# Cross-attention of two heads at a time written out period by period, and a key load of three parts in two transfers

## What was changed

The loop over periods is gone: each engine's 34 periods are written out one after the other, with constants for what was counted in registers (SyncE's loop of loads stays). The order of the 50 stacked rows changes: the two rows of the maximum come first, then the leading part twice, then the remainder for the keys; for the queries leading, remainder, leading. So both copies of a head's leading key part stand side by side, and one transfer fills them, which reads its source twice; a head takes two key transfers for three.

```diff
--- before.py
+++ after.py
@@ -171,10 +171,10 @@
 
     def store(sp):
         sp.wait_ge(s_const, 2)
-        sp.dma_start(q_parts[:, 2 * DH:2 * DH + 2, :], zeros[:].bitcast(F32).rearrange("n (r t) -> n r t", r=2)).then_inc(s_store, 16)
+        sp.dma_start(q_parts[:, 0:2, :], zeros[:].bitcast(F32).rearrange("n (r t) -> n r t", r=2)).then_inc(s_store, 16)
         sp.wait_ge(s_hi, 4)
         sp.wait_ge(s_low, 4)
-        for first, part in ((0, 0), (DH, 0), (2 * DH + 2, 1)):
+        for first, part in ((2, 0), (2 + 2 * DH, 0), (2 + DH, 1)):
             for c in range(FC):
                 for b in range(B):
                     dst = q_parts.rearrange("(b c h) r t -> b c h r t", b=B, c=FC)[b, c, :, first:first + DH, :]
@@ -443,7 +443,7 @@
     BUFS, UNITS, RING = 4, 16, 4
     PAIRS_ALL = NH // 2
     LAG_S, LAG_V = UNITS + 4, UNITS + 6
-    ROW = 2 * DH
+    ROW = 0
     with ExitStack() as life:
         def sb(name, shape, dt):
             return life.enter_context(nc.sbuf_tensor(name, shape, dt))
@@ -473,7 +473,7 @@
                  "row", "flag", "s_ready", "exp", "clamp", "pv", "pv_read", "o", "o_div", "o_read")
         s = {n: sem("xa_" + n) for n in names}
         PV_BANK, FLAG_ROW, FLAG_AT, O_AT = 6, 96, 400, 256
-        KQ_DMAS = 8
+        KQ_DMAS = 6
         block = life.enter_context(nc.Block())
 
         def pair(i, r):
@@ -481,13 +481,8 @@
             return p if not isinstance(p, int) or 0 <= p < PAIRS_ALL else None
 
         def periods(engine, period):
-            for r in range(3):
+            for r in range(PAIRS_ALL + 2):
                 period(0, r)
-            with engine.Fori(0, 7) as i:
-                for r in range(3, 3 + BUFS):
-                    period(i, r)
-            for r in range(3, 6):
-                period(7, r)
 
         def of_scores(i, r, jj):
             return (i, r - 1 - (jj < 4), (jj - 4) % UNITS)
@@ -511,9 +506,9 @@
                 wait(sp, s["s_ready"], UNITS * (p - BUFS + 1))
                 for h in range(2):
                     at = 64 * h
-                    sp.dma_start(k_st[b][at:at + DH, :].bitcast(F32), k_parts[0, bass.ds(2 * p + h, 1)]).then_inc(s_kq[b], 16)
-                    sp.dma_start(k_st[b][at + DH:at + 2 * DH, :].bitcast(F32), k_parts[1, bass.ds(2 * p + h, 1)]).then_inc(s_kq[b], 16)
-                    sp.dma_start(k_st[b][at + ROW + 2:at + QROWS, :].bitcast(F32), k_parts[0, bass.ds(2 * p + h, 1)]).then_inc(s_kq[b], 16)
+                    sp.dma_start(k_st[b][at + 2:at + 2 + 2 * DH, :].bitcast(F32),
+                                 k_parts[0:1, 2 * p + h].broadcast_to([2, DH, S])).then_inc(s_kq[b], 16)
+                    sp.dma_start(k_st[b][at + 2 + 2 * DH:at + QROWS, :].bitcast(F32), k_parts[1, bass.ds(2 * p + h, 1)]).then_inc(s_kq[b], 16)
                     sp.dma_start(q_st[b][at:at + QROWS, :].bitcast(F32), q_parts[bass.ds(2 * p + h, 1)]).then_inc(s_kq[b], 16)
                 wait(sp, s["pv"], UNITS * (p - BUFS + 1))
                 sp.dma_start(v_st[b][:], v_heads.rearrange("b h p c w -> p (b h) (c w)")[:, bass.ds(2 * p, 2)]
```

## The computation

```python
q = (query @ Wq + bq).reshape(B, Nq, H, D).transpose(0, 2, 1, 3)
k = (key_value @ Wk + bk).reshape(B, Nkv, H, D).transpose(0, 2, 1, 3)
v = (key_value @ Wv + bv).reshape(B, Nkv, H, D).transpose(0, 2, 1, 3)
attn = jnp.einsum('bhqd,bhkd->bhqk', q, k) * scale
attn = jnp.clip(attn, -CLAMP, CLAMP)
attn = jax.nn.softmax(attn, axis=-1)
attn = jnp.where(jnp.any(jnp.isnan(attn)), jnp.asarray(1.0 / Nkv, attn.dtype), attn)
x = jnp.einsum('bhqk,bhkd->bqhd', attn, v).reshape(B, Nq, Cq)
return x @ Wo + bo
```

## Where the time went without the edit

| what | value |
|---|---|
| median of 3 runs | 1688.29 us (1681.44 to 1699.98) |
| profiled execution | 1686.61 us, span 1684.8 us |
| TensorE busy (matmul) | 1476.5 us, 88% |
| VectorE busy | 1134.3 us, 67% |
| ScalarE busy | 787.1 us, 47% |
| granted TensorE clock, mean | 0.905 of full |
| transfers of keys into k_st | 192 of 256 KB |

### Its profile

One profiled execution on the slowest core, in us unless ns is written; L12 is line 12 of the kernel. 1 busy time (PEld: TensorE's weight loads), 2 busy tenths in 40 slices (PEclk: granted clock), 3 DMA queues, 4 the chain that ended last, 5 costly groups with the idle time before them and its releaser, 6 DMA issues. The chain is left out here.

```text
span 1684.8 us, 33766 instructions
## 1 busy us (share of the span) xinstructions
PE 1476.5 (88%) x12152; PEld 948.5 (56%) x12152; DVE 1134.3 (67%) x1787; ACT 787.1 (47%) x1017; POOL 90.3 (5%) x63
## 2 busy tenths in 40 slices
PE   5698936999898998988989889979497999999999
PEld 4587822444343443444434344445375899999998
DVE  7466647888586785877858778726376655555554
ACT  2233311777476574766747667732272322222221
POOL 3122241000000000000000000002000000000000
PEclk9899965899698797998979889998699899999999
DMA  4999999767375665656756565003541111110100
GB/s 123 312 337 338 341 246 122 117 96 108 55 97 78 81 99 78 87 76 94 100 76 88 75 88 74 2 8 108 147 108 54 51 51 51 51 51 30 44 25 25
DMA packets 116885, 176.64 MB, mean 105 GB/s; under 512 B 13103, under 2 KB 77500, under 8 KB 113660
## 3 DMA queue, kind: packets, MB, share of 16 engines
q1 hardware_dynamic: 116732, 174.62, 49.8%
HBM read 111.48 MB, written 62.00 MB: 103 GB/s over the span
## 5 line engine op out<-in xcount | busy, mean ns | idle before, releaser
L696 DVE TENSOR_REDUCE mx<-psum 128x2 f32<-128x1024 f32 x512 | 615.2, 1221 | 143.3 <-PE psum L556 125.5
L651 ACT ACTIVATE probs<-psum 128x1024 f32<-128x1024 f32 x512 | 524.2, 1025 | 267.2 <-PE psum L579 261.6
L596 PE MATMUL psum<-probs,v_st 128*17 128x256 f32 x4096 | 355.8, 415 | 24.7 <-DVE spare L771 20.3
L556 PE MATMUL psum<-k_st,q_st 50*128 50x512 f32 x1024 | 246.5, 479 | 74.5 <-ACT pick L642 30.1
L579 PEld LDWEIGHTS psum<-q_st,k_st 50*128 50x128 f32 x2048 | 165.3, 200 | 257.7 <-issue 156.7
L579 PE MATMUL psum<-q_st,k_st 50*128 50x256 f32 x2048 | 276.2, 350 | 11.5 <-DVE mx L696 7.3
L1339 ACT ACTIVATE hid<-psum,b_cur 128x512 f32<-128x512 f32 x128 | 88.3, 690 | 251.7 <-PE psum L1307 234.8
L1319 PEld LDWEIGHTS psum<-w_parts,hid_parts 128*128 128x128 f32 x1536 | 185.4, 192 | 0.6
L1319 PE MATMUL psum<-w_parts,hid_parts 128*128 128x256 f32 x1536 | 185.6, 283 | 0.0
L1307 PE MATMUL psum<-x_parts,w_parts 128*128 128x512 f32 x768 | 180.6, 396 | 0.0
L556 PEld LDWEIGHTS psum<-k_st,q_st 50*128 50x128 f32 x1024 | 107.7, 207 | 108.2 <-issue 40.8
(11 more groups left out here) (164 smaller groups left out, 1467.9 us busy)
## 6 DMA issues: line engine op xcount, KB each, us to landing
k_st<-k_parts SPq DMA_DIRECT2D x192, 256.0 KB
k_parts<-kparts SPq DMA_DIRECT2D x64, 512.0 KB, 5.1
v_heads<-vals SPq DMA_DIRECT2D x16, 1088.0 KB, 8.6
v_st<-v_heads SPq DMA_DIRECT2D x32, 544.0 KB, 13.5
w<-in_e_w SPq DMA_DIRECT2D x16, 1024.0 KB, 5.1
ctx_a<-in_ctxT SPq DMA_DIRECT2D x32, 256.0 KB, 4.7
qk_stacked<-qk_bf SPq DMA_DIRECT2D x24, 256.0 KB
ctx_b<-in_ctxT SPq DMA_DIRECT2D x32, 128.0 KB, 4.6
```

What stands on the lines that cost most here:

```text
L556: mm = pe.matmul(psum[:, m_banks(jj) + h, :], q_st[b][rows, qc * P:qc * P + P], k_st[b][rows, kb * 512:kb * 512 + 512], start=True, stop=True)
L596: mm = pe.matmul(psum[at:at + VW, PV_BANK + of[1] % 2, 0:T], v_st[b][:, h, c * VW:c * VW + VW], probs[:, u % RING, h, k * T:k * T + T], st ...
L651: act.activation(probs[:, u % RING], psum[:, s_banks(jj):s_banks(jj) + 2, :], ACT.Exp).then_inc(s["exp"], 1)
L696: v.tensor_reduce(mx[:, r % 2, jj, :], psum[:, m_banks(jj):m_banks(jj) + 2, :], AX.X, ALU.max).then_inc(s["m_read"], 1)
```

## A guess before measuring

The prediction took TensorE to bound the stage, with VectorE and ScalarE having slack. From 1688 us it took 97 us for six jumps back and added 3 us for new small waits: 1594 us, range 1572 to 1622 us.

## On the chip

Slower: a run takes 2.7% more time than it did.

The kernel became slower: 1738.56 us (1735.16 to 1746.78) against 1694.13 us (1681.44 to 1705.12) for the kernel before on the same chips. The ratio is 1.0272, with a 95% interval of 1.0184 to 1.036. The profiled execution has a span of 1733.4 us and a mean granted clock of 0.894; the span before was 1684.8 us.

What follows compares the result with a forecast made beforehand.

Steps and rivals of the forecast that it cites:

- The step that failed: Key transfer in the load of a pair: same bytes in two DMAs for three, four pairs ahead; no time given.
- the lead of four pairs: Key transfer is made four pairs ahead of use; listed under what should cost little, with no size of its own.
- the loop's six jumps back: Loop around the periods: stalls up to 4.2 us, then half clock; mean 16.2 us a jump, 97 us saved.
- The side named as strongest: Straight stream of 34 periods: 28 periods each lose 16.2 us, about 2045 us; slower by over 1% 0.03.
- the forecast's own working: Loss at a jump from matmuls missing against 422 in 40 us, as (422 - 266) / 422 x 40 = 14.8 us.

## Review

### Why the prediction was wrong

**The main cause.** The merged key transfer (one transfer that fills both copies of a head's leading key part) is confined to two of the 16 DMA engines. The load of a pair of heads then takes 27.1 us, longer than the 22.8 us in which a pair is computed at full clock (measured with the two copies interleaved). TensorE waits for the load in nearly every period (a period is the work on one pair; 36.5 us of waits in 400 us), and its granted clock falls to 0.50 after the wait. With the two copies in two transfers again, and the straight code kept, the kernel took 1600.9 us against 1738.6 us: the merged transfer costs 138 us.

**The step that failed.** The prediction said that the key transfer moves the same bytes in two DMAs for three, four pairs ahead of use, and gave it no time. The bytes are the same, but here the load's time was set by the two engines that carried most of them. The source was written as 2 copies x 16 rows x 4096, the outermost dimension being the two copies. Of a pair's load, about 584 KB then lie on each of the two engines (two transfers of 256 KB for each, and a sixteenth of the rest, if that is spread over all); in 27.1 us that is 22 GB/s for an engine, an estimate from the sizes. Three observations show the two engines: a DMA share down to 0.12 (2/16) at 51 to 52 GB/s; exactly two packets in flight for 69% of the time from 500 to 900 us, and fewer for 0.4% (before, fewer than two for 42%); and small packets that fall by 30 a head where a transfer saved on all engines lets them fall by 16. The Trainium skill says it in "DMA: Bandwidth & Descriptors", sections "Why a DMA increments its semaphore by 16 and not by 1" and "Rules for kernel authors": the number of engines is the largest, up to 16, that divides the outermost dimension of both sides, so a leading broadcast of c copies leaves at most c engines. The trace agrees, with 0.12 of the share; with the 16 rows outermost, still in one transfer that reads its source twice, the share in a load is 1.02 to 1.10 and the kernel took 1591.5 us.

**Why the lead of four pairs did not help.** Loading ahead hides how long one load takes, not a rate that is too low. Each pair takes 27.1 us of the two engines, and TensorE would take one every 22.8 us; once the loads that were made in advance are used up, the load sets the pace. The counter-test is the dose: with the merged transfer for only one head of each pair, the kernel took 1602.3 us, like the one without any. A pair's load then took about 22 us (at least two packets in flight for 97.5% of the time, pairs 22.8 us apart), so it only just fits. That is more than the 17 us that 360 KB would take at the rate above: a 16 KB packet took a median of 0.62 us in the kernel after, where mostly two were in flight, and 2.05 us in the kernel with two transfers, where about 16 were whenever a load ran, so the time does not go by one rate.

**What was right, and hidden.** The forecast was that the loop's six jumps back cost 97 us (each a stall of about 4 us of TensorE and of VectorE, and a stretch at half the clock) and that straight code saves them. With two transfers for the copies, the straight code took 1600.9 us against 1695.2 us with the loop: 94 us. The new order of the rows is in that number too; no run takes it out alone. Its full stretches have 418 to 422 matmuls in 40 us at clock 1.00, and the longest own wait at the maxima is 1.0 us. The Trainium skill, in "Runtime: NRT & Kernel Launch", section "Instruction fetch mechanics", says that a taken branch out of the window of code held stalls until its target is fetched, and that straight code is read ahead. The trace of the kernel before agrees: all six stalls of TensorE at the jumps (3.9 to 4.2 us) begin within 0.3 us of the start of a 16 KB packet on an instruction queue, and without the jumps none is left at the maxima. That the fetch is what holds TensorE is not shown by a run of its own.

**Gains and costs do not add.** With the merged transfer and the loop the kernel took 1731.5 us, with the merged transfer and straight code 1738.6 us. In the kernel before, four looped periods take 107 us, 26.8 us each, just below the 27.1 us of a load, so the loop's stalls fall into the time in which TensorE would wait anyway; with the merged transfer and the loop the pairs are 26.8 us apart as well. What that kernel loses against the one before (1731.5 against 1695.2 us) lies in the start (first scores at 303.2 us against 281.6 us) and, by this reading, in the straight periods ahead of the loop and behind it, which the loop did not slow and the load does. The straight code's gain of 94 us is there only when the load is faster than a period.

**Where the 138 us lie.** By the traces of the kernel after and of the one with two transfers, the time from the first scores to the last is 855.7 us against 742.2 us, so 113.5 us of waits and low clock; and the first scores start at 302.4 us against 281.9 us, so 20.5 us more at the start, where ScalarE, and TensorE behind it, waits for a small constant that lies behind the first loads in the queue (45.1 us against 29.3 us, which is 16 of these 20.5 us).

**The side named as strongest.** The prediction's way to a slower kernel was that the straight stream is not fetched in time, at about 2045 us. The outcome was on the slower side, but not by this mechanism: the kernel after has no such stall from 500 to 900 us, and the branches of VectorE in it cost at most 0.8 us each there. One stall that fits it was seen, of 2.5 us, in the kernel with two transfers: that stretch of 40 us held 346 matmuls for 422, about 7 us lost by the forecast's own working. The prediction looked for the risk in the part that it had priced, and none in the transfer that it had passed over.

### What to carry to other kernels

Price a transfer by the engines that it runs on, and not by its bytes alone: look at which dimension is outermost on both sides, and put a broadcast of few copies inside the rows, not around them. A DMA share that falls while the bytes stay the same need not be a gain; stretches at 0.12 are two engines of 16. When two limits lie close together (here a load of 27.1 us and a looped period of 26.8 us), taking one away shows nothing until the other is gone too, so the parts of a change are tried one by one.

### What the hardware showed that was not expected

- Two engines moved 51 to 52 GB/s, 26 GB/s each, while 16 engines at full share moved 115 to 142 GB/s in the loads of the kernel with two transfers, 7 to 9 GB/s each. So going from 16 to two engines costs much less than a factor of eight. The packets show the same: one of 16 KB took a median of 0.62 us in the kernel after and 2.05 us with two transfers (500 to 900 us); why they are slower when 16 are in flight is open.
- With the copies interleaved row by row, the 16 engines reached 175 to 180 GB/s for part of a load. Its median of 1591.5 us lies below the 1600.9 us of the two transfers, but the intervals of their ratios overlap, and the profiled run of the latter lost about 7 us in its one bad stretch, so a difference in time is not shown.
